# Context keys and values of a latent attention layer made in pieces inside the recurrent layer before it

### What is the reference?

```python
x = _L0_xattn_ref(x, ctx_2048, ...)   # recurrent layer 0 (scan over tokens, gate, feed-forward)
x = _L1_xattn_ref(ctx_2048, x, ...)   # latent attention
x = _L2_xattn_ref(x, ctx_2048, ...)   # recurrent layer 1
x = _L3_xattn_ref(x, ctx_2048, ...)   # cross attention

def _L1_xattn_ref(x, latents, attention_mask, ...):          # x is the context here
    h = jnp.concatenate([x, latents], axis=1)                # 256 context rows, then 256 latent rows
    q = (latents @ q_w + q_b).reshape(b, k_len, NH, DH)
    kv = (h @ kv_w + kv_b).reshape(b, p + k_len, NH, DH, 2)
    kmat, v = (kv[..., 0], kv[..., 1])
    attn = jnp.einsum('bkhd,bnhd->bhkn', q, kmat) / DH
    ...                                                      # mask, softmax
    attn_out = jnp.einsum('bhkn,bnhd->bkhd', attn, v).reshape(b, k_len, H)
    attn_out = attn_out @ out_w + out_b + residual
    out = rmsnorm(attn_out, postnorm_w)
    out = jax.nn.gelu(out @ mlp_w1 + mlp_b1) @ mlp_w2 + mlp_b2
    return out + residual
```

### What does the change do?

Layer 0 gets guest pieces too: 42 of them make the latent layer's context keys and values (with the keys' bias) and store them to DRAM. They lie in the steps t = 1 to 7 and, eight of them, behind the last scan, three of these behind the layer's last product `E_FV`. The 8 product pieces move to earlier slots (steps -1 and 0). The piece bookkeeping becomes a table, the next weights and context of a piece are loaded as soon as its matmuls are done, and the first `wrep` copy of layer 0 and 1 comes earlier (slot 13 of step -1). The latent layer loads keys and values instead of making them; the values' bias goes once through `wo` into `out_b`; the products in the tail of a latent step stand in another order.

```diff
-PE_END = [C_OT, D_FV, C_GNT, GUEST, C_WO, GUEST, E_XT, GUEST, GUEST, E_FK, E_FR, E_FV]
+PE_END = ([C_OT, D_FV, C_GNT, GUEST, C_WO, GUEST, GUEST, E_XT, GUEST, GUEST, E_FK, E_FR, E_FV, GUEST, GUEST, GUEST],
+          [C_OT, D_FV, C_GNT, GUEST, C_WO, GUEST, E_XT, GUEST, GUEST, E_FK, E_FR, E_FV])
...
-GUEST_SLOTS = {0: (2, 4, 6, 8, 10, 14), 1: (2, 4, 6, 8, 10, 14), 2: (2, 8, 10, 14), 6: (2, 8, 10, 14), 7: (1, 3, 5, 8, 11, 14)}
...
-PRODUCT_SLOTS = {0: (2, 5, 8, 14), 1: (3, 5, 8, 14)}
+GUEST_SLOTS = ({1: (2, 4, 6, 8, 12, 14), 2: (2, 8, 10, 14), 6: (2, 8, 10, 14), 7: (1, 3, 5, 7, 9, 11, 13, 14), B: range(8)},
+               {0: (2, 4, 6, 8, 10, 14), 1: (2, 4, 6, 8, 10, 14), 2: (2, 8, 10, 14), 6: (2, 8, 10, 14),
+                7: (1, 3, 5, 8, 11, 14), B: range(4)})
+PRODUCT_SLOTS = ({-1: (13, 14), 0: (2, 3, 5, 8, 10, 11)}, {})
+STREAMED = range(2, 7)
...
         rwkv_layer(nc, 0, k, s, rw(0), t["x"], scratch[0], v_rows,
+                   guest=dict(ctxT=t["ctxT"], keys_w=t["l_wk"].rearrange("(c p) n -> p c n", p=P),
+                              values_w=t["l_wv"].rearrange("(c p) n -> p c n", p=P), keys=latent_keys,
+                              values=latent_values, bias=True),
...
 # recurrent layer, ScalarE
+                        if st.first_t == -1 and g == FIRST_DECAY_AT:
+                            next_decay(1 - st.parity, st.n(-1), 0)
...
 # latent layer, DMA queue
-                        wait_apart(sp, s, s["l_ct_made"], up_to(n + 1, 2, 2))
-                        wait_apart(sp, s, s["l_ctx"], up_to(n + 1, 16, 16))
-                        sp.dma_start(ctok[:, :, :], cs[n + 2]).then_inc(s["l_ctx"], 16)
...
+                        load_keys(n + 1)
+                        wait_apart(sp, s, s["l_values"], up_to(n, NC, NC))
+                        load_values(n + 1)
...
 # latent layer, TensorE
+                def value_bias_through_wo():
+                    pe.wait_ge(s["l_bias_row"], 1)
+                    pe.wait_ge(s["l_late_weights"], 16 * 6)
+                    for c in range(NC):
+                        m = pe.matmul(O[1][:, :], value_bias[:, c, :], wo[:, c, :], start=(c == 0), stop=(c == NC - 1))
+                    m.then_inc(s["l_bias_row"], 1)
...
-                                    pe.wait_ge(s["l_xnt"], up_to(n - 1, NC, NC))
+                                    pe.wait_ge(s["l_residual"], up_to(n - 1, 2, 2))
...
                     if st.more:
-                        queries(st)
+                        x_keys(st)
                     if st.this:
                         turn(n, PAIRS - 1, 1)
...
                     if st.more:
-                        ctx_keys(st)
+                        queries(st, 0)
...
                         values(st, NC - 1)
-                    if st.more and st.this:
-                        for tt in range(TT):
-                            ctx_values(n + 1, tt)
+                    if st.more:
+                        queries(st, 1)
...
                             product_tm(V[tt], wo, aT, tt).then_inc(s["l_out_made"], 1)
-                    if st.more:
-                        x_keys(st)
+                    if st.more and st.this:
+                        for tt in range(TT):
+                            x_values(n + 1, tt)
                     if st.this:
-                        pe.wait_ge(s["l_residual"], up_to(n, 2, 2))
                         for tt in range(TT):
                             pe.wait_ge(s["l_normed"], up_to(n, 2, tt + 1))
...
                         m.then_inc(s["l_nt_made"], 1)
-                    if st.more and st.this:
-                        for tt in range(TT):
-                            x_values(n + 1, tt)
```

More of the change, by code:

```diff
@@ L2 @@
 from contextlib import ExitStack
+from dataclasses import dataclass
 import concourse.bass as bass
@@ L139, in slots, with context_sem @@
     return (last if st.first_t == B - 1 else table)[g]
-def guest_slots(t):
-    return GUEST_SLOTS[2 if 2 <= t < 6 else t] if 0 <= t < B else ()
+@dataclass
+class Piece:
+    t: int
+    slot: int
+    product: int
+    made: int
+    out: int = 0
+    streamed: bool = False
+    kind: int = 0
+    batch: int = 0
+    q: int = 0
+    gw: int = 0
+    home: str = ""
+    load: int = 0
+    weights: int = 0
+    next_weights: tuple = ()
+    next_batch: int = -1
+def context_sem(home):
+    return "guest_ctx" if home == "gc" else "guest_ctx" + home[-1]
@@ new lines, in all_pieces @@
+def all_pieces():
+    layers, made, out, gw, loads, weights = [], 0, 0, 0, dict(gc=0, e0=0, e1=0, xin0=0, xin1=0), 0
+    for layer in range(2):
+        listed, unit, held = [], 0, {}
+        for t in range(-1, B + 1):
+            like = 2 if 2 <= t < 6 else t
+            streamed = t in STREAMED
+            slots_ = sorted([(g, i, -1) for i, g in enumerate(GUEST_SLOTS[layer].get(like, ()))] +
+                            [(g, i, 1) for i, g in enumerate(PRODUCT_SLOTS[layer].get(t, ()))])
+            for g, i, product in slots_:
+                if product > 0:
+                    listed.append(Piece(t, g, sum(p.product >= 0 for p in listed), made))
+                else:
+                    per = 4 if streamed else 2
+                    u, batch = unit + i // per, (unit + i // per) // 2
+                    home = CONTEXT_IN[layer].get(batch, "gc")
+                    sem = context_sem(home)
+                    if held.get(home) != batch:
+                        held[home], loads[sem] = batch, loads.get(sem, 0) + 1
+                    listed.append(Piece(t, g, -1, made, out, streamed, u % 2, batch, i % per, gw, home, loads[sem],
+                                        0 if streamed else weights + (1 if t < 2 else 2)))
+                    out, gw = out + 1, gw + streamed
+                made += 1
+            unit += len(GUEST_SLOTS[layer].get(like, ())) // (4 if streamed else 2)
+        weights += 2
+        guests = [p for p in listed if p.product < 0]
+        for p in guests:
+            after = [n for n in guests if n.out > p.out]
+            here = [n for n in after if n.home == p.home]
+            stream = [n for n in after if n.streamed]
+            if here and here[0].batch != p.batch:
+                p.next_batch = here[0].batch
+            if p.streamed and stream:
+                p.next_weights = (stream[0].kind, stream[0].q)
+        layers.append(listed)
+    return layers
@@ L147 @@
+PIECES = all_pieces()
 class Step:
@@ L154, in __init__ @@
         self.parity = t % 2
[L155 to L157 removed]
+        self.u = 0 if u is None else u
         self.wkv = 0 <= t < B
@@ L166, in n, with pieces, at @@
         return self.t + (B * self.layer - behind)
[L168 to L174, removed]
+    def pieces(self, slot=None):
+        return [p for p in PIECES[self.layer] if p.t == self.first_t and slot in (None, p.slot)]
+    def at(self, value, per):
+        return value if isinstance(self.u, int) else self.u * per + value
     def job(self, j):
@@ L265, in rwkv_layer @@
         wrep, guest_bank = k["V"]
+        pieces_here = PIECES[layer]
         if products:
@@ L268, in rwkv_layer, with guest_weights, guest_stage @@
             product_out = [x[:, :].rearrange("p (o n) -> p o n", n=E) for x in (c0, c1, e0, e1)]
[L270 to L284, removed]
+        context = dict(e0=cm(e0), e1=cm(e1), xin0=cm(xin[0]), xin1=cm(xin[1]), gc=gc[:, :, :])
+        first_streamed = [p for p in pieces_here if p.streamed][0]
+        def guest_weights(p):
+            return ((wfk, wfv) if p.t < 2 else (wk, wv))[p.kind]
+        def guest_stage(p):
+            if p.streamed:
                 return gs[:, :]
-            return (xr[1][:, i % 2, :] if st.first_t < 2 else m1[:, i % 2 * E:i % 2 * E + E])
-        def guest_bank_of(st):
-            return guest_bank[:, 0:T] if st.stream else guest_bank[:, :]
+            return xr[1][:, p.out % 2, :] if p.t < 2 else m1[:, p.out % 2 * E:p.out % 2 * E + E]
         s = sems
@@ L355, in load_piece, with store_product @@
                         .then_inc(s["guest_gw"], 16)
[L357 to L383, removed]
+                def store_product(p):
+                    i = p.product
                     if i % 2 == 1:
+                        wait_apart(sp, s, s["guest_read"], p.made + 1)
                         sp.dma_start(products["out"][i // 4][:, 2 * (i // 2 % 2):2 * (i // 2 % 2) + 2, :],
@@ L389, in store_product, with store_piece @@
                     if i == 7:
+                        load_guest_weights(wfk, wfv)
+                def store_piece(st, p):
+                    if p.product >= 0:
+                        return store_product(p)
+                    batch, q, sem = st.at(p.batch, 1), p.q, s[f"guest_out{p.out % 2}"]
+                    wait_apart(sp, s, s["guest_made"], st.at(p.made + 1, 8))
+                    if p.next_weights:
+                        load_piece(*p.next_weights)
+                    if p.next_batch >= 0:
+                        load_context(p.home, st.at(p.next_batch, 1))
```

(157 more changed lines are left out.)

232 lines of the change are left out of this document (97 added, 135 removed).

### What did one profiled run look like?

How to read it: one execution, slowest core, us unless ns; L and a number is a source line. 1 busy time by engine, 2 the same in 40 slices (tenths; PEclk the granted TensorE clock), 3 DMA queues, 4 the chain that set the end, 5 groups by cost and what they waited for, 6 DMA issues and landing times. The chain is left out here.

```text
span 3227.2 us, 37936 instructions
## 1 busy us (share of the span) xinstructions
PE 2847.7 (88%) x13648; PEld 1799.0 (56%) x13648; DVE 1695.9 (53%) x2510; ACT 940.7 (29%) x1801; POOL 1117.6 (35%) x879
## 2 busy tenths in 40 slices
PE   5788889888759999999999999867899989997977
PEld 3455555655335666565665666535555655664545
DVE  1678777787723333332424333213767867786622
ACT  1223322332213343342424333212222332232222
POOL 1766675667400000000000000004766666666400
PEclk9999999999879999999999999988999989998999
DMA  4464333433224000000000000042444434444224
GB/s 152 119 156 132 105 102 91 112 100 101 57 70 157 9 15 7 16 8 22 8 15 7 15 9 1 7 152 66 133 128 137 119 107 113 120 123 138 76 95 150
DMA packets 112152, 262.25 MB, mean 81 GB/s; under 512 B 9552, under 2 KB 34128, under 8 KB 110944
## 3 DMA queue, kind: packets, MB, share of 16 engines
q1 hardware_dynamic: 111968, 259.78, 28.0%
HBM read 224.13 MB, written 35.63 MB: 80 GB/s over the span
## 5 line engine op out<-in xcount | busy, mean ns | idle before, releaser
L1056 DVE TENSOR_TENSOR_SCAN r_ring<-V,r_ring 128x512 f32<-128x512 f32 x512 | 594.2, 1205 | 170.0 <-ACT V L804 160.9
L878 POOL TENSOR_TENSOR r_ring<-r_ring,r_kT 128x1020 f32<-128x1020 f32 x256 | 602.5, 2354 | 0.0
L892 POOL TENSOR_TENSOR r_ring<-r_ring,r_rT 128x1024 f32<-128x1024 f32 x96 | 226.1, 2355 | 228.6 <-DVE r_ring L1056 228.6
L1551 POOL TENSOR_TENSOR l_xnew<-l_xtok,l_b 128x512 f32<-128x512 f32 x16 | 19.9, 1266 | 819.5 <-DMA x_after<-l_xnew 777.4
L867 POOL TENSOR_TENSOR r_m<-r_m,r_ext 128x1024 f32<-128x1024 f32 x80 | 174.0, 2175 | 289.3 <-DVE r_m L1036 289.3
L1472 ACT ACTIVATE l_probs<-l_probs,l_small 128x512 f32<-128x512 f32 x256 | 182.6, 714 | 303.6 <-DVE l_small L1579 303.3
L1574 DVE CUSTOM_DVE_ANT_0 l_probs<-V,l_maskb 128x512 f32<-128x512 f32 x256 | 166.9, 689 | 188.6 <-PE V L1250 188.4
L1234 PE MATMUL D<-l_xnT,l_w 128*128 128x256 f32 x1024 | 238.8, 388 | 1.8 <-ACT l_xnT L1532 1.8
L1310 PE MATMUL D<-l_w,l_hidden 128*128 128x512 f32 x512 | 234.9, 604 | 0.0
L1234 PEld LDWEIGHTS D<-l_xnT,l_w 128*128 128x128 f32 x1024 | 191.7, 192 | 68.9 <-issue 39.3
L652 PE MATMUL O<-r_ring,red 128*32 128x256 f32 x2048 | 165.1, 404 | 43.6 <-POOL r_ring L892 29.2
(11 more groups left out here) (192 smaller groups left out, 4506.3 us busy)
## 6 DMA issues: line engine op xcount, KB each, us to landing
r_ring<-v_rows SPq DMA_DIRECT2D x256, 512.0 KB
x_after<-r_xr SPq DMA_DIRECT2D x16, 512.0 KB, 6.8
l_w<-in_l_w SPq DMA_DIRECT2D x2, 4096.0 KB, 25.3
v_rows<-r_vb SPq DMA_DIRECT2D x256, 31.9 KB
r_xin<-in_x SPq DMA_DIRECT2D x8, 512.0 KB, 7.2
r_xr<-in_x SPq DMA_DIRECT2D x8, 512.0 KB, 7.8
l_xtok<-x_after SPq DMA_DIRECT2D x8, 512.0 KB, 3.8
l_ctok<-in_ctx SPq DMA_DIRECT2D x8, 512.0 KB, 3.8
```

The costliest lines, as they stand in the source:

```text
L878: pool.tensor_tensor(kv[:, :, 1:T], kv[:, :, 1:T], kT[parity][:, c:c + 1, 0:T - 1].broadcast_to([P, 4, T - 1]), ALU.mult).then_inc(s["kv"], 1)
L892: pool.tensor_tensor(ring[g % RING][:, :, :], ring[g % RING][:, :, :], rT[st.parity][:, g // 4:g // 4 + 1, :].broadcast_to([P, 4, T]), ALU ...
L1056: dve.tensor_tensor_scan(half, wrep[:, :], half, 0.0, ALU.mult, ALU.add)\
```

### How long did it take before?

| what | before |
|---|---|
| time, median of 3 runs | 3237.61 us (3229.44 to 3238.87) |
| the profiled execution: its own time / span | 3229.19 us / 3227.2 us |
| mean granted TensorE clock | 0.947 |
| busy: TensorE / VectorE / ScalarE / GpSimd | 88% / 53% / 29% / 35% |
| first latent DMA issue (`l_ctok`) | 956.5 us |
| first latent matmul | 967.97 us |
| first and last scan start, layer 0 | 98.9 and 882.9 us |
| first and last scan start, layer 1 | 2236.0 and 3057.6 us |

### Faster or slower?

Run time went down by 1.6%.

| what | before | after |
|---|---|---|
| time, median (all runs) | 3236.94 us (3229.44 to 3238.87, 4 runs) | 3178.74 us (3168.9 to 3183.79, 4 runs) |
| ratio after / before | | 0.984, 95% interval 0.9821 to 0.9859 |
| the profiled execution: its own time / span | 3229.19 / 3227.2 us | 3168.9 / 3167.1 us |
| mean granted TensorE clock | 0.947 | 0.956 |
| busy: TensorE / VectorE / ScalarE / GpSimd | 88 / 53 / 29 / 35% | 89 / 53 / 30 / 35% |

The kernel became 58 us faster. A later series with the same changed kernel gave a ratio of 0.9814 (0.9798 to 0.9831).

What follows compares the result with a forecast made beforehand. TensorE was taken to bound the latent layer and not quite the first recurrent layer. About -103 us on the latent side and +52 on the recurrent side gave about -51, so 3187 us, between 3160 and 3213.

Steps and rivals of the forecast that it cites:

- Latent layer, forecast -103 us: Latent layer: context products, their transposes and batch 0's share leave, less bias product and waits; net about -103 us.
- each tail loses 15 us: Each of seven latent tails: context keys 7.07, values 7.13 and transposes about 1 us go; 106 us in all.
- batch 0's share: Start of the latent layer: batch 0's context work goes, about 15 us.
- The allowance for waits, 14 us: Latent steps: without fillers the first feed-forward product stands closer behind its normalised rows; 2 us a step, 14 in all.
- Layer 0's scans, forecast +41 us: Between layer 0's scans: pieces rise from 28 to 106 us, 78 more, costing about +41 us.
- The price was taken from layer 1: Layer 1 against layer 0 before: 71 us more TensorE piece work cost 37.6 us, a little over half.
- Behind the last scan, forecast +11 us: Behind layer 0's last scan: five pieces before the last product cost about 4 us, three behind delay latent loads about 7.
- its 16 us: Behind layer 0's last scan: TensorE idle 16 of 40 us at clock 0.76, room for part of 28 us of pieces.
- The rival that every moved piece would come back in full as a stall: Layer 0: all 113 us return, 2 us more lost per latent tail; about 3250 us; chance of slower 0.04.

### Why was the prediction right?

The main cause of the gain is the context work that left TensorE in the latent layer. There TensorE was busy 1127 of 1142 us; after the change it had 100 us less to do and the stretch from the first score to the last feed-forward matmul took 95.4 us less, and the layer's start 9.8 less. Putting 98.7 us of other matmuls back into the same seven tails (the end of a batch's step, where the next batch is prepared) brought 95.7 us back. Against this stand 52 us lost in layer 0, and the difference, with some 7 us won at other places, is the measured 58 to 60 us. The forecast was -51; the 7 us were not in it.

- **Latent layer, forecast -103 us, measured -105.** The step that each tail loses 15 us, and batch 0's share too, held. The allowance for waits, 14 us, was nearly right in sum (the work alone came to -117, measured were -105) and wrong in place: 2 us for each tail were allowed, and the wait for the normalised rows was 0.5 to 0.7 us, 4.6 in all. Batch 0's step lost more: without its fillers (products set between its scores) it shrank by 12.5 us (108.4 to 95.9 from its first score to batch 1's), where 18.6 us of matmuls had gone net (7.1 of values, 15.2 of batch 1's context work, less 3.7 for the bias product). TensorE is idle there for 5.9 us before and 6.2 after, so the other 6 us are no new waits: its matmuls ran at a granted clock of 0.95 instead of 1.00.
- **The new order was not priced, and it carries over a quarter of the gain of the latent stretch.** With the products removed but the old order kept, the stretch took 1073.6 us instead of 1046.5. The old order leaves waits of 1.2 and 1.0 us in a tail, and behind the first the clock fell to 0.50. The forecast's 2 us a tail were for another wait and took for granted that something fills these holes; the new order fills them with the halves of the query product.
- **Layer 0's scans, forecast +41 us, measured +39.6 (+47.3 in a second profile of the same kernel, +40.4 and +43.3 in two runs that altered the latent tail alone).** The price was taken from layer 1, which carries such pieces already: a little over half a microsecond for each microsecond of pieces. The sum came out, and in part by luck, for it is not all TensorE time of the pieces. With three quarters of the pieces' matmuls left out, 21.3 of the 39.6 us went and 18.3 stayed. These 18.3 lie at the two ends. The 33rd of the layer's 256 scans, the first of batch 1, starts

```profile
183.89 2.34 DVE L1056 TENSOR_TENSOR_SCAN r_ring<-V,r_ring 128x512 f32<-128x512 f32 x2 [3.19 <-ACT V L804]
...
192.59 2.34 DVE L1117 TENSOR_TENSOR_SCAN r_ring<-V,r_ring 128x512 f32<-128x512 f32 x2 [3.05 <-ACT V L865]
...
192.58 2.34 DVE L1119 TENSOR_TENSOR_SCAN r_ring<-V,r_ring 128x512 f32<-128x512 f32 x2 [2.79 <-ACT V L867]
```

  before the change, after it, and with three quarters left out, that is 85.0, 95.1 and 94.8 us behind the layer's first scan. This step holds no latent piece, only product pieces (weights multiplied for the cross layer), six where there were four; it costs 10.0 us of the 39.6. The last batch's scans take 94.7, 108.4 and 104.5 us; that step holds eight latent pieces. The six steps between lost 15.8 us with the change and, with three quarters left out, nothing. Which part of the two ends is the earlier place of the product pieces, copies on ScalarE (17 us more in the layer), stores or loads was not separated. The one wait of 13.6 us for a context load, in the last step, is not the most of it: with the pieces of this step in later slots the wait is gone, and the scans took 827.9 us, and with three quarters of the matmuls left out 799.5 us against 802.3; but those traces show runs slower than their median, and by the times (ratio 0.9782 against 0.984 and 0.9814, and 0.97 against 0.9732) later slots may save some 10 us. What the wait costs stays open.
- **Behind the last scan, forecast +11 us, measured +12.5.** The five pieces before the layer's last product, and two of the last step that start behind the last scan, cost 4.6 us: between the last scan and this product TensorE was idle for 16.0 us before the change, at a mean clock of 0.80, and for 2.5 after it, at 1.00. The forecast had its 16 us from another stretch (920 to 960 us), of which 10.5 lie behind the product, so there it was right by luck. The three pieces behind it cost 7.9 us, since the latent loads wait for their stores: the first load is issued 3.9 us after the last store of layer 0's output before the change and 13.5 us after it with the change. TensorE there, before the change:

```profile
918.22 1.94 PE L492 MATMUL D<-ident,r_c 128*128 128x128 f32 x8 [6.35 <-ACT r_c L692]
925.86 9.94 PE L499 MATMUL D<-r_e,r_wfk 128*128 128x256 f32 x32 [5.70 <-DVE r_e L984]
...
942.50 7.03 PE L507 MATMUL D<-r_wfv,r_e 128*128 128x512 f32 x16
967.97 1.11 PE L1229 MATMUL D<-ident,l_ctok 128*128 128x128 f32 x4 [18.43 <-DMA l_par<-in_l_par]
```

and after it:

```profile
967.96 3.72 PE L652 MATMUL V<-r_xin,r_wk 128*128 128x256 f32 x16 [0.82 <-ACT r_m L856]
971.52 7.07 PE L561 MATMUL D<-r_e,r_wfk 128*128 128x256 f32 x32
...
985.29 7.03 PE L569 MATMUL D<-r_wfv,r_e 128*128 128x512 f32 x16
992.16 3.62 PE L652 MATMUL V<-r_xin,r_wk 128*128 128x256 f32 x16
...
1018.63 1.11 PE L1296 MATMUL D<-ident,l_xtok 128*128 128x128 f32 x4 [13.84 <-DMA l_wq<-in_l_wq]
```

  The waits of 6.35 and 5.70 us are filled by pieces, and the product that took 9.94 us behind a wait takes 7.07.

- **Not in the forecast at all: 7.6 us in layer 1 (3.1 to 7.6 in the seven traces with the change), and not by the earlier copy of the decay.** By the landmarks 6.3 us go at the layer's start. The first `wrep` copy (the decay, which the scan reads) was moved ahead of the next batch's preparation on ScalarE. Before, the first scan waited for it:

```profile
2228.33 1.22 DVE L1048 TENSOR_TENSOR r_uv<-D,r_vb 128x1024 f32<-128x1024 f32 x1
2236.01 2.34 DVE L1056 TENSOR_TENSOR_SCAN r_ring<-V,r_ring 128x512 f32<-128x512 f32 x2 [6.47 <-ACT V L804]
...
2247.54 4.56 DVE L1056 TENSOR_TENSOR_SCAN r_ring<-V,r_ring 128x512 f32<-128x512 f32 x4
```

  and after, it follows at once:

```profile
2173.93 1.22 DVE L1109 TENSOR_TENSOR r_uv<-D,r_vb 128x1024 f32<-128x1024 f32 x1
2175.07 2.33 DVE L1117 TENSOR_TENSOR_SCAN r_ring<-V,r_ring 128x512 f32<-128x512 f32 x2
...
2193.14 4.56 DVE L1117 TENSOR_TENSOR_SCAN r_ring<-V,r_ring 128x512 f32<-128x512 f32 x4
```

  This stretch shortened by 5.9 to 6.4 us in all seven traces with the change, but the fifth scan (the last row of each) starts 19.2 us behind the row of `r_uv` in both: the scans wait for the next results instead, and the head start is used up. What the layer keeps it wins later: from the first scan of its fifth batch to that of its sixth it took 109.6 us before and 102.0 to 104.1 us in the seven traces. There the trace of before has a wait of TensorE of 3.9 us for nothing that the profile shows, and none of the seven has it. The cause was not tested; the earlier loads of the pieces' weights and context, which the change brought to this layer too, are one candidate.

The rival that every moved piece would come back in full as a stall, so that the kernel ended at 3250 us, did not occur: 52 of the 113 us came back. The others went into idle TensorE time (113.5 us between the scans before, 89.7 after, and 13.5 of the 16.0 us before the layer's last product) and into faster matmuls (granted clock 0.95 instead of 0.93 between the scans, 0.94 instead of 0.77 behind them). (The rival's own terms, 113 us back, 103 gone and 14 more in the tails, add up to 3262 us, not 3250.)

The Trainium skill, page "Perfetto Trace Analysis", section "Optimization Strategy", says that where the most contended engine changes over the kernel, interleaving the regimes may help. This case agrees and gives a price: of 105 us taken from the stretch where TensorE bounds, 52 came back in the layer where TensorE still had gaps.

### What carries over to other kernels?

Before moving work from a stretch that an engine bounds into one where that engine has gaps, look for a stage that already carries such work: the difference of two like stages gave a cost per microsecond (0.53) that met the measured sum (39.6 us for 78, 0.51), though not the steps in which it was paid. Taking work out of a saturated stretch opens holes where that work had covered waits; put what is left into those holes in the same change (27 us here). Judge a long wait by what the stage still waits for when it is gone: of the longest one in layer 0, 13.6 us, the traces gave back some 3 us at most, and the times some 10, not clear of the noise. And follow a head start beyond its landmark: 6.3 us won at a first scan were gone by the fifth.

### What was not expected of the hardware?

In the latent tail with the old order two idle gaps of 1.19 and 1.03 us, about 5 us apart, went with a granted TensorE clock of 0.50 for some 6.8 us of that tail; it fell between the two gaps, before the second began. The slower matmuls (16.3 us over the layer) cost more than the idle time itself (10.8 us).

The changed kernel's own times spread by 15 us over the runs of a series. Between two profiles of it layer 0's scans took 823.6 and 831.3 us, 7.7 of the 12.7 us by which the spans differ, while the latent stretch took 1046.5 and 1046.6: in these two the spread lies mostly in a stage where engines wait for each other, and the saturated one hardly varies. A stretch of the trace therefore told differences apart that the medians could not.
